# A state-space block's softplus computed by GpSimd instead of VectorE, in an attention, Mamba-2 and cross-attention kernel

## The chip, the cores and the metric

The kernel runs on all 8 cores of one Trainium2 chip. Each core handles half of one of the four batch rows, with no traffic between cores. The metric is the device time in microseconds of the slowest core. A core has five engines that each run their own instruction list in order: TensorE (PE, matmuls and weight loads), VectorE (DVE), ScalarE (ACT), GpSimd (POOL) and SyncE (SP, which issues DMAs). They meet only at semaphores: an instruction can wait until a counter has reached a value, and an engine whose next instruction waits does nothing else.

## The reference

Two layers run one after the other on x of shape (4, 1024, 256). The first is cross-attention with 16 heads over 77 context rows and a layer norm; the second is a Mamba-2 block with a residual and a second cross-attention of 8 heads. What matters here is the Mamba-2 block's step size dt, of 8 heads per token:

```
zxbcdt = _rms(x, norm_w) @ in_proj_w
dt    = softplus(zxbcdt[..., -8:] + dt_bias)
xBC   = silu(conv_b + sum(padded[:, k:k+L, :] * conv_w[:, k] for k in range(4)))
A     = -exp(A_log);  decay = exp(dt * A);  dbx = dt[..., None] * xh
h_t   = h_{t-1} * decay_t + dbx_t (x) B_t;   y_t = h_t . C_t
```

Softplus(v) is max(v, 0) + log(1 + exp(-|v|)). With e = exp(-|v|) and z = e / (e + 2) the logarithm is a series in odd powers of z, 2z (1 + z²/3 + z⁴/5 + ...), which is what the kernel computes, without a logarithm.

## The kernel before, in words

A core works through 8 tiles of 128 tokens: 4 that only bring the state up to date (tiles 0 to 3, `PRE`), and 4 whose output is kept. The work is a software pipeline written out by hand: `run_steps(iterations, blocks, ...)` goes through iterations 0 to 12 and in each through a list of (block, lag) pairs; block runs on tile i - lag. Each engine has such a list (`steps`, and `last_steps` for the final iterations), so what is queued behind what is that list's order. Nothing else reorders it.

In one iteration VectorE does for tile i the shift and normalisation of the first softmax (L772, L778, L884 to L893), for tile i - 1 the first layer norm (`y0_add` L806, the mean L808, `y0_scale` L816, `y0_norm` L821), and for tile i - 2 `hn_norm` (L857), `dt_in` (L906, L908: adds dt_bias and makes -|v|), the softplus of 15 steps `dt_out` (L918 to L941), and the 12 convolution taps of x (`conv`, L953). Of the 15 steps 6 stand behind the softmax's sums, and 9 stand between the taps, one behind each.

GpSimd does in iteration i: `h_scale` (tile i - 2), `state_tail` (i - 4), `halo` (i - 2, the three columns that the convolution needs from the tile before), `residual` (i - 1), `seg_in` (i - 3, from tile 4 on), `u_scale` (i - 4), `conv_bc` (i - 2: six operations L519 and L522, the taps of B and C), `x_weight` (i - 3, tiles 0 to 3: L485, L486) or `x_dt` (i - 3, tiles 4 to 7: L442), `y0_scale` (i - 1: L447, L449, the reciprocal standard deviation of the layer norm, made with a power of -0.5), `x2_scale`, `x_tail`. The reciprocal root is what `y0_norm` on VectorE waits for.

ScalarE does in its order, near the end of an iteration: `decay` (L638, which makes `cs_exp`), `b_move`, `x_weigh` (L622, eight operations, waits for `x_weight`; tiles 0 to 3), and then `y0_square` (L606, the variance that `y0_scale` waits for). TensorE's `attend0` (L1181) makes the sums that `y0_add` reads, and its `turn_hn` (L1189) opens the next tile's projections and waits for `hn_norm`.

So there is a ring through one iteration: `y0_norm` of tile t, its root mean square, `hn_norm`, the projections, `conv_in_bc` on ScalarE (L669, L672), `conv_bc` on GpSimd, `x_weight`, `x_weigh`, `y0_square`, `y0_scale`, `y0_norm` of tile t + 1. And there is one through VectorE's own list.

Of the kernel before, what the change touches and what calls it, by code (L numbers as in the profile page):

```python
# [168 lines left out]
def build(nc, a, out):  # L169
    ctx = ExitStack()  # L170
    with ctx:
        def sb(name, shape, dt=F32):
# [14 lines left out]
        gamma, beta, bo, dtb, a_neg, bounds = (  # L187
            rv[:, ROWS[n]] for n in ("gamma", "beta", "bo", "dt_bias", "A_log", "bounds"))
# [26 lines left out]
        mhalf = sb("mhalf", [P, 1])  # L215
# [5 lines left out]
        dts = sb("dts", [P, 6, HM])  # L221
        dt_a = sb("dt_a", [P, 2, 2, HM])
# [36 lines left out]
        dt_ps = ps[2][:, 256:256 + HM]  # L259
# [147 lines left out]
        def _(pool):  # L407
# [131 lines left out]
            pool.wait_ge(ld_small, 32)  # L539
            pool.wait_ge(consts, 4)  # L540
# [5 lines left out]
            last_steps = [(h_scale, 2), (state_tail, 4), (halo, 2), (seg_in, 3), (conv_bc, 2), (u_scale, 4), (x_dt, 3),  # L546
# [9 lines left out]
        def _(act):  # L556
# [208 lines left out]
        def _(dve):  # L765
# [138 lines left out]
            def dt_in(t):  # L904
                dve.wait_ge(dt_done, t + 1)
                dve.tensor_tensor(dts[:, 0, :], dt_ps, dtb, ALU.add).then_inc(dt_step, 1)  # L906
                dve.wait_ge(dt_step, 2 * t + 1)
                dve.scalar_tensor_tensor(dts[:, 1, :], dts[:, 0, :], -1.0, dts[:, 0, :], ALU.mult, ALU.min).then_inc(dt_step, 1)  # L908

            def dt_out(n, t):  # L910
                v, e, z, z2, q = (dts[:, m, :] for m in (0, 2, 3, 4, 5))
                dt, da = dt_a[:, t % 2, 0, :], dt_a[:, t % 2, 1, :]
                if n == 0:
                    dve.wait_ge(dt_exp, t + 1)
                else:
                    dve.wait_ge(softplus, (DT_STEPS - 1) * t + n)
                if n == 0:
                    i = dve.tensor_scalar(q, e, 2.0, None, ALU.add)  # L918
                elif n == 1:
                    i = dve.reciprocal(q, q)  # L920
                elif n == 2:
                    i = dve.tensor_tensor(z, e, q, ALU.mult)
                elif n == 3:
                    i = dve.tensor_tensor(z2, z, z, ALU.mult)
                elif n == 4:
                    i = dve.tensor_scalar(q, z2, 1.0 / 15, None, ALU.mult)
                elif n < 11:
                    i = dve.scalar_tensor_tensor(q, q, 1.0 / (23 - 2 * n), z2, ALU.add, ALU.mult)
                elif n == 11:
                    i = dve.scalar_tensor_tensor(q, q, 1.0, z, ALU.add, ALU.mult)  # L930
                elif n == 12:
                    i = dve.tensor_scalar(v, v, 0.0, None, ALU.max)
                elif n == 13:
                    if t > 1:
                        dve.wait_ge(dbx_ready, full(t - 1))
                        dve.wait_ge(weight_ready, min(t - 1, PRE))
                        dve.wait_ge(cs_done, t - 1)
                        dve.wait_ge(seg_ready, full(t - 1))
                    i = dve.scalar_tensor_tensor(dt, q, 2.0, v, ALU.mult, ALU.add)
                else:  # L940
                    dve.tensor_tensor(da, dt, a_neg, ALU.mult).then_inc(a_ready, 1)  # L941
                    return
                i.then_inc(softplus, 1)
# [14 lines left out]
            DT_FIRST = 6  # L958

            def dt_first(t):  # L960
                for n in range(DT_FIRST):
                    dt_out(n, t)
# [81 lines left out]
            for r, part in enumerate(bf16_parts(MASKED1, 3)):  # L1044
# [7 lines left out]
                     (next_state, 4), (bound_state, 3), (dt_in, 2), (s0_sums, 0), (dt_first, 2), (s0_norm, 0), (conv_x_first, 2),  # L1052
                     (gate_in, 2), (conv_x_rest, 2), (y0_add, 1), (y0_scale, 1), (causal, 3), (x2_add, 4), (y0_norm, 1), (mix, 3),
# [14 lines left out]
            for r in range(4):  # L1068
# [419 lines left out]
```

## Time and profile before

| what | us |
|---|---|
| three runs, median (lowest to highest) | 262.82 (261.57 to 264.63) |
| the profiled execution | 261.6 |
| its span on the slowest core, 7 (all cores: 253.4 to 259.9) | 259.9 |
| busy in the span: PE, DVE, ACT, POOL | 236.3, 195.6, 119.2, 95.2 |
| mean granted TensorE clock, core 7 (cores: 0.954 to 0.985 of full) | 0.954 |

The span is from a core's first instruction to its last; the execution's time holds 1.7 us beside it. A share of busy time is a mean over stages of different kinds. Rows of a timeline give start, length, engine, line, operation, output and inputs with their sizes; in square brackets stands the idle time of that engine just before, and whose instruction ended it. Where instructions on one engine overlap in the records, starts are compared with starts.

### The profile page before, as it was taken

The numbers are of one execution on the slowest core, as the hardware profiler recorded it, in microseconds if no ns is written. First come the engines' busy times: TensorE is split into PE (matmuls) and PEld (weight loads), VectorE is DVE, ScalarE is ACT, GpSimd is POOL, SyncE is SP. The second block draws the span as 40 slices with busy tenths as digits, with TensorE's granted clock in tenths as the row PEclk, the third lists the DMA queues.
The fourth block names the chain that finished last, engine by engine and source line by source line (L and its number), as shares of the span: only waits on it lengthen the run. The fifth ranks groups of instructions, "written<-read, shape, count | busy, mean of one in ns | idle before, by whom it ended". The sixth has DMA issues, their size and how long they took to land.

```text
span 259.9 us, 3885 instructions; the slowest of 8 cores (253.4 to 259.9 us)
## 1 busy us (share of the span) xinstructions
PE 236.3 (91%) x1197; PEld 182.4 (70%) x1197; DVE 195.6 (75%) x498; ACT 119.2 (46%) x335; POOL 95.2 (37%) x168
## 2 busy tenths in 40 slices
PE   8989699998969999999979969979988979999994
PEld 6976687767749857769667658567856758667773
DVE  5469373676977959989899889986888799966460
ACT  0084021426345468557665566237543753443511
POOL 8200070032425044346247276182666537121100
PEclk9999869999995999999999979988997999999999
DMA  4999910102010000010010000000000000000000
GB/s 78 296 242 316 254 34 3 42 0 43 0 42 3 1 23 23 0 42 3 1 42 1 20 3 0 0 23 1 0 3 0 1 0 4 20 0 21 3 20 20
DMA packets 10676, 10.56 MB, mean 41 GB/s; under 512 B 1824, under 2 KB 10016, under 8 KB 10656
## 3 DMA queue, kind: packets, MB, share of 16 engines
q1 hardware_dynamic: 10368, 10.27, 14.3%
q8 instruction: 10, 0.16, 0.3%
q10 hardware_dynamic: 288, 0.05, 0.1%
q14 instruction: 10, 0.08, 0.1%
HBM read 9.79 MB, written 0.52 MB: 40 GB/s over the span
## 4 chain that ended last, share of the span: by engine, by line
PE 39%; DVE 33%; issue 7%; SPq 6%; ACT 6%; DMA 5%; POOL 2%; DVEq 0%; POOLq 0%; ACTq 0%
DVE xbc L953 9%; PE ps L1181 8%; PE ps L1202 5%; PE ps L1164 5%; DMA wl<-in_Wq1T 5%; PE ps L1129 4%; SPq L398 3%; DVE sc L893 3%; PE ps L1174 2%; DVE sm L884 2%; PE ps L1311 2%; PE ps L1262 2%; DVE mx L772 2%; PE ps L1325 2%; PE ps L1353 1%
## 5 line engine op out<-in xcount | busy, mean ns | idle before, releaser
L1181 PE MATMUL ps<-vo,pT 128*128 128x256 f32 (+1 forms) x200 | 47.4, 384 | 1.0 <-ACT pT L569 1.0
L1181 PEld LDWEIGHTS ps<-vo,pT 128*128 128x128 f32 (+1 forms) x200 | 37.2, 193 | 8.4 <-issue 4.0
L953 DVE SCALAR_TENSOR_TENSOR xbc<-raw,cols,xbc 128x128 f32<-128x128 f32 x96 | 39.8, 429 | 1.1 <-ACT xbc L672 1.1
L1164 PE MATMUL ps<-qk,xT 128*128 128x462 f32 (+1 forms) x96 | 37.1, 508 | 0.6 <-DVE qk L1002 0.6
L1202 PEld LDWEIGHTS ps<-hnT,w_in 128*128 128x128 f32 x180 | 25.7, 222 | 7.2 <-issue 4.2
L1202 PE MATMUL ps<-hnT,w_in 128*128 128x128 f32 x180 | 27.7, 311 | 2.3 <-ACT qk L705 2.0
L1164 PEld LDWEIGHTS ps<-qk,xT 128*128 128x128 f32 x96 | 18.1, 190 | 13.6 <-issue 11.0
L563 ACT ACTIVATE sc<-sc 128x462 f32<-128x462 f32 (+1 forms) x32 | 16.4, 529 | 23.6 <-DVE sc L778 23.2
L447 POOL TENSOR_SCALAR st<-st 128x1 f32<-128x1 f32 x24 | 4.9, 205 | 55.5 <-ACT junk L606 21.6
L519 POOL TENSOR_TENSOR bc_part<-raw,cols 128x128 f32<-128x128 f32 (+1 forms) x24 | 13.4, 557 | 17.5 <-ACT xbc L672 16.3
L778 DVE TENSOR_TENSOR sc<-ps,mx 128x462 f32<-128x462 f32 (+1 forms) x32 | 17.9, 559 | 2.3
L772 DVE TENSOR_REDUCE mx<-ps 128x6 f32<-128x462 f32 (+1 forms) x32 | 17.6, 550 | 2.2 <-PE ps L1168 1.3
L672 ACT ACTIVATE xbc<-raw,cols 128x128 f32<-128x128 f32 x44 | 18.7, 484 | 0.5
L522 POOL TENSOR_TENSOR xbc<-xbc,bc_part 128x128 f32<-128x128 f32 (+1 forms) x24 | 17.6, 732 | 1.9
L569 ACT COPY pT<-ps 128x512 f32<-128x512 f32 (+1 forms) x28 | 12.9, 492 | 8.4 <-PE ps L1174 8.2
L1174 PEld LDWEIGHTS ps<-ident,sc 128*128 128x128 f32 (+1 forms) x100 | 12.3, 145 | 4.6 <-issue 2.9
L1174 PE MATMUL ps<-ident,sc 128*128 128x128 f32 (+1 forms) x100 | 15.2, 285 | 0.3
L526 POOL TENSOR_TENSOR xb<-xb,rv 128x256 f32<-128x256 f32 x8 | 5.9, 741 | 23.9 <-DMA xb<-in_x 23.9
L893 DVE TENSOR_TENSOR sc<-sc,sm 128x1232 f32<-128x1232 f32 x8 | 13.9, 1744 | 0.1
L449 POOL TENSOR_TENSOR st<-st,mhalf 128x1 f32<-128x1 f32 x24 | 13.2, 549 | 2.0
L884 DVE TENSOR_REDUCE sm<-sc 128x16 f32<-128x1232 f32 x8 | 11.5, 1432 | 1.4 <-ACT sc L563 1.4
L821 DVE SCALAR_TENSOR_TENSOR h<-hg,st,rv 128x256 f32<-128x256 f32 x8 | 4.6, 572 | 10.3 <-POOL st L449 10.3
(176 smaller groups left out, 471.2 us busy)
## 6 DMA issues: line engine op xcount, KB each, us to landing
w_in<-in_in_proj SPq DMA_DIRECT2D x1, 1288.0 KB, 14.9
wk<-in_Wk SPq DMA_DIRECT2D x4, 256.0 KB, 7.1
wqT<-in_WqT SPq DMA_DIRECT2D x2, 512.0 KB, 8.6
xT<-in_xT SPq DMA_DIRECT2D x8, 128.0 KB, 2.3
wv<-in_Wv SPq DMA_DIRECT2D x1, 1024.0 KB, 11.6
wo<-in_Wo SPq DMA_DIRECT2D x1, 1024.0 KB, 14.9
xb<-in_x SPq DMA_DIRECT2D x8, 128.0 KB, 2.2
w_out<-in_out_proj SPq DMA_DIRECT2D x1, 512.0 KB, 15.0
```

What stands on the lines that cost most here:

```text
L522: pool.tensor_tensor(x, x, bc_part[:, 0:c - JB, :], ALU.add).then_inc(bc_tap[k], 1)
L563: return act.activation(sc[:, h0 * SK:h1 * SK], sc[:, h0 * SK:h1 * SK], ACT.Exp)
L672: e = act.activation(xbc[:, t % 3, j, :], raw[:, j, HALO:], ACT.Identity, bias=cb[:, j:j + 1], scale=cw[:, j, HALO:TAPS])
L772: dve.tensor_reduce(mx[:, h0:h1], ps[g][:, 0:(h1 - h0) * SK].rearrange("p (h k) -> p h k", k=SK), axis=AX_X, op=ALU.max).then_inc(mxs[g], 1)
L778: dve.tensor_tensor(sc[:, h0 * SK:h1 * SK].rearrange("p (h k) -> p h k", k=SK), ps[g][:, 0:(h1 - h0) * SK].rearrange("p (h k) -> p h k", k ...
L884: dve.reduce_sum(sm0[:, :], sc0[:, t % 2, :].rearrange("p (h k) -> p h k", k=SK), AX_X).then_inc(s0_sum, 1)
L893: dve.tensor_tensor(s, s, sm0[:, :].unsqueeze(2).to_broadcast([P, H0, SK]), ALU.mult).then_inc(s0_prob, 1)
L953: i = dve.scalar_tensor_tensor(x, raw[:, j, k - 1:k - 1 + P], cw[:, j, k - 1:k], x, ALU.mult, ALU.add)
L1164: pe.matmul(ps[g][:, 0:w], xT[:, k, :], qk0[:, k, h0 * SK:h0 * SK + w], start=(k == 0), stop=False)
L1174: m = pe.transpose(dst[0:rows, i * P:(i + 1) * P], sc[:, k * P:k * P + rows], ident[:, :])
L1181: m = pe.matmul(acc, pT[0:rows, k, :], vo[0:rows, k * D:(k + 1) * D], start=(k == 0), stop=(k == len(kts) - 1))
L1202: m = pe.matmul(ps[6 + g][:, c:c + P], w_in[:, k, DI + j * P:DI + (j + 1) * P], hnT[:, k, :], start=(k == 0), stop=(k == KD - 1))
```

## The change

The 15 steps of the softplus move from VectorE to GpSimd, as two blocks: `dt_first`, 9 steps, behind `conv_bc` of the same tile, and `dt_rest`, 6 steps, behind `halo` of the next iteration. [...] The buffer `dts` gets two halves, as the value now lives into the next iteration. On VectorE the taps stand alone, and `gate_in` stands ahead of all 12 taps where it stood between the fourth and the fifth.

```diff
+SERIES = (2.0000000078777487, 0.6666631593507957, 0.40024853723539416, 0.27961418833618995, 0.281746572692005)
...
-        dts = sb("dts", [P, 6, HM])
+        dts = sb("dts", [P, 2, 6, HM])
...
             # GpSimd
+            DT_STEPS, DT_FIRST = 15, 9
+            def dt_out(n, t):
+                v, e, z, z2, q = (dts[:, t % 2, m, :] for m in (0, 2, 3, 4, 5))
+                dt, da = dt_a[:, t % 2, 0, :], dt_a[:, t % 2, 1, :]
+                if n == 0:
+                    pool.wait_ge(dt_exp, t + 1)
+                    i = pool.tensor_scalar(q, e, 2.0, None, ALU.add)
+                    ...
+                pool.wait_ge(softplus, (DT_STEPS - 1) * t + n)
+                if n == 1:
+                    i = pool.tensor_tensor(q, q, minus[:, :], ALU.pow)
+                elif n == 2:
+                    i = pool.tensor_tensor(z, e, q, ALU.mult)
+                elif n == 3:
+                    i = pool.tensor_tensor(z2, z, z, ALU.mult)
+                elif n == 4:
+                    i = pool.tensor_scalar(q, z2, SERIES[4], SERIES[3], ALU.mult, ALU.add)
+                elif n in (5, 7, 9):
+                    i = pool.tensor_tensor(q, q, z2, ALU.mult)
+                elif n in (6, 8, 10):
+                    i = pool.tensor_scalar(q, q, SERIES[(10 - n) // 2], None, ALU.add)
+                elif n == 11:
+                    i = pool.tensor_tensor(q, q, z, ALU.mult)
+                elif n == 12:
+                    i = pool.tensor_scalar(v, v, 0.0, None, ALU.max)
+                elif n == 13:
+                    ...
+                    i = pool.tensor_tensor(dt, q, v, ALU.add)
+                else:
+                    pool.tensor_tensor(da, dt, a_neg, ALU.mult).then_inc(a_ready, 1)
...
-            steps = [(h_scale, 2), (state_tail, 4), (halo, 2), (residual, 1), (seg_in, 3),
-                     (u_scale, 4), (conv_bc, 2), (x_weight, 3), (x_dt, 3), (y0_scale, 1), (x2_scale, 4), (x_tail, 3)]
+            steps = [(h_scale, 2), (state_tail, 4), (halo, 2), (dt_rest, 3), (residual, 1), (seg_in, 3),
+                     (u_scale, 4), (conv_bc, 2), (dt_first, 2), (x_weight, 3), (x_dt, 3), (y0_scale, 1), (x2_scale, 4), (x_tail, 3)]
...
             # VectorE
-                     (next_state, 4), (bound_state, 3), (dt_in, 2), (s0_sums, 0), (dt_first, 2), (s0_norm, 0), (conv_x_first, 2),
-                     (gate_in, 2), (conv_x_rest, 2), (y0_add, 1), ...
+                     (next_state, 4), (bound_state, 3), (dt_in, 2), (s0_sums, 0), (s0_norm, 0),
+                     (gate_in, 2), (conv_x, 2), (y0_add, 1), ...
```

On GpSimd, behind the taps of B and C in an iteration whose tile i - 3 is one of the first four. Before (`bc_part`, `xbc`: the taps; `ecs<-dt_a,ecs`: `x_weight`; `st`: `y0_scale`):

```order
L519 TENSOR_TENSOR bc_part<-raw,cols 128x128 [waits bc_tap2]
L522 TENSOR_TENSOR xbc<-xbc,bc_part 128x128 [waits bc_parts]
L485 TENSOR_TENSOR ecs<-dt_a,ecs 128x8 [waits a_ready,cs_exp]
L486 TENSOR_TENSOR ecs<-ecs 128x8
L447 TENSOR_SCALAR st<-st 128x1 [waits y0_var]
```

And now (L571 and L574 are the taps, L492 is `x_weight`):

```order
L574 TENSOR_TENSOR xbc<-xbc,bc_part 128x128 [waits bc_parts]
L508 TENSOR_SCALAR dts<-dts 128x8 [waits dt_exp]
L513 TENSOR_TENSOR dts<-dts,minus 128x8 [waits softplus]
L515 TENSOR_TENSOR dts<-dts 128x8 [waits softplus]
L517 TENSOR_TENSOR dts<-dts 128x8 [waits softplus]
L519 TENSOR_SCALAR dts<-dts 128x8 [waits softplus]
L521 TENSOR_TENSOR dts<-dts 128x8 [waits softplus]
L523 TENSOR_SCALAR dts<-dts 128x8 [waits softplus]
L521 TENSOR_TENSOR dts<-dts 128x8 [waits softplus]
L523 TENSOR_SCALAR dts<-dts 128x8 [waits softplus]
L492 TENSOR_TENSOR ecs<-dt_a,ecs 128x8 [waits a_ready,cs_exp]
```

Nine operations now stand between the last tap and `x_weight`, each waiting for the one before it; `y0_scale` stands behind them too.

On VectorE, between the softmax's sums and the layer norm, for a tile of the second four. Before:

```order
L888 RECIPROCAL sm<-sm 128x16 [waits s0_fix]
L918 TENSOR_SCALAR dts<-dts 128x8 [waits dt_exp]
L920 RECIPROCAL dts<-dts 128x8 [waits softplus]
L922 TENSOR_TENSOR dts<-dts 128x8 [waits softplus]
L924 TENSOR_TENSOR dts<-dts 128x8 [waits softplus]
L926 TENSOR_SCALAR dts<-dts 128x8 [waits softplus]
L928 SCALAR_TENSOR_TENSOR dts<-dts 128x8 [waits softplus]
L893 TENSOR_TENSOR sc<-sc,sm 128x1232 [waits s0_rec]
L953 SCALAR_TENSOR_TENSOR xbc<-raw,cols,xbc 128x128 [waits last_tap0]
L928 SCALAR_TENSOR_TENSOR dts<-dts 128x8 [waits softplus]
L953 SCALAR_TENSOR_TENSOR xbc<-raw,cols,xbc 128x128 [waits last_tap0]
```

And now (L946 is the normalisation, L997 `gate_in`, L972 the taps):

```order
L941 RECIPROCAL sm<-sm 128x16 [waits s0_fix]
L946 TENSOR_TENSOR sc<-sc,sm 128x1232 [waits s0_rec]
L997 SCALAR_TENSOR_TENSOR wk<-wk,ps 128x512 [waits z_tanh]
L972 SCALAR_TENSOR_TENSOR xbc<-raw,cols,xbc 128x128 [waits last_tap0] x4
L972 SCALAR_TENSOR_TENSOR xbc<-raw,cols,xbc 128x128 [waits tap1]
```

Six small operations are gone from ahead of the normalisation and nine from between the taps, and `gate_in` has moved ahead of the taps.

## Rows read from the trace of the kernel before

**Rows 1.** The page's head.

```profile
span 259.9 us, 3885 instructions; the slowest of 8 cores (253.4 to 259.9 us)
```

**Rows 2.** Timeline of VectorE, iteration 5: start, length, engine, line, operation, [idle before].

```profile
119.54 0.33 DVE L918 TENSOR_SCALAR dts<-dts 128x8 f32<-128x8 f32 x1
...
121.01 1.65 DVE L893 TENSOR_TENSOR sc<-sc,sm 128x1232 f32<-128x1232 f32 x1
...
123.04 0.15 DVE L928 SCALAR_TENSOR_TENSOR dts<-dts 128x8 f32<-128x8 f32 x1
123.12 0.34 DVE L953 SCALAR_TENSOR_TENSOR xbc<-raw,cols,xbc 128x128 f32<-128x128 f32 x1
...
125.95 0.87 DVE L953 SCALAR_TENSOR_TENSOR xbc<-raw,cols,xbc 128x128 f32<-128x128 f32 x3
126.73 0.41 DVE L806 SCALAR_TENSOR_TENSOR h<-ps,xb 128x256 f32<-128x256 f32 x1
...
128.99 0.48 DVE L821 SCALAR_TENSOR_TENSOR h<-hg,st,rv 128x256 f32<-128x256 f32 x1 [1.12 <-POOL st L449]
```

**Rows 3.** Timeline of GpSimd, the same iteration.

```profile
116.49 0.74 POOL L526 TENSOR_TENSOR xb<-xb,rv 128x256 f32<-128x256 f32 x1 [1.98 <-DMA xb<-in_x]
118.91 0.40 POOL L519 TENSOR_TENSOR bc_part<-raw,cols 128x128 f32<-128x128 f32 x1 [1.68 <-ACT xbc L672]
...
121.44 1.53 POOL L522 TENSOR_TENSOR xbc<-xbc,bc_part 128x128 f32<-128x128 f32 x1
124.96 0.33 POOL L485 TENSOR_TENSOR ecs<-dt_a,ecs 128x8 f32<-128x8 f32 x1 [1.99 <-ACT ecs L638]
125.25 0.38 POOL L486 TENSOR_TENSOR ecs<-ecs 128x8 f32<-128x8 f32 x1
128.07 0.19 POOL L447 TENSOR_SCALAR st<-st 128x1 f32<-128x1 f32 x1 [2.44 <-ACT junk L606]
128.34 0.55 POOL L449 TENSOR_TENSOR st<-st,mhalf 128x1 f32<-128x1 f32 x1
```

**Rows 4.** Timeline of ScalarE, the same iteration: `x_weigh` and `y0_square`.

```profile
125.37 1.75 ACT L622 ACTIVATE dbxt<-ps,ecs 128x64 f32<-128x64 f32 x8 [0.25 <-POOL ecs L485]
127.38 0.51 ACT L606 ACTIVATE junk<-h,st 128x256 bf16<-128x256 f32 x1 [0.26 <-DVE st L808]
```

**Rows 5.** Timeline of TensorE, the same iteration: the last sums of `attend0`.

```profile
121.12 2.76 PE L1181 MATMUL ps<-vo,pT 128*128 128x256 f32 x12
```

**Rows 6.** One line's instructions, L486: shortest, median and longest in ns.

```profile
L486 POOL TENSOR_TENSOR ecs<-ecs x4: 198/378/382, 90.5 to 144.6; 128x8 f32<-128x8 f32 x4
```

**Rows 7.** Groups by line of GpSimd: `x_weight`.

```profile
L485 POOL TENSOR_TENSOR ecs<-dt_a,ecs 128x8 f32<-128x8 f32 x4 | 1.3, 323 | 11.9 <-ACT ecs L638 11.9
```

**Rows 8.** Timeline of GpSimd, iterations 2 and 3.

```profile
73.13 0.19 POOL L447 TENSOR_SCALAR st<-st 128x1 f32<-128x1 f32 x1 [5.07 <-ACT junk L606]
...
90.09 0.43 POOL L485 TENSOR_TENSOR ecs<-dt_a,ecs 128x8 f32<-128x8 f32 x1 [5.91 <-ACT ecs L638]
```

**Rows 9.** Timelines of GpSimd and VectorE, iteration 7.

```profile
165.64 1.04 POOL L442 TENSOR_TENSOR wqT<-x_tok,dt_a 128x512 f32<-128x512 f32 x1 [4.41 <-ACT x_tok L611]
...
167.75 0.41 DVE L806 SCALAR_TENSOR_TENSOR h<-ps,xb 128x256 f32<-128x256 f32 x1
```

**Rows 10.** Timeline of GpSimd, iteration 8.

```profile
189.23 1.09 POOL L442 TENSOR_TENSOR wqT<-x_tok,dt_a 128x512 f32<-128x512 f32 x1
191.97 0.19 POOL L447 TENSOR_SCALAR st<-st 128x1 f32<-128x1 f32 x1 [1.66 <-ACT junk L606]
```

**Rows 11.** Timelines of VectorE and GpSimd, iteration 9 to 10, the last tile.

```profile
218.77 2.50 DVE L953 SCALAR_TENSOR_TENSOR xbc<-raw,cols,xbc 128x128 f32<-128x128 f32 x3
...
218.93 1.94 POOL L532 TENSOR_TENSOR seg<-tri,dt_a 128x1024 f32<-128x1024 f32 x1 [1.36 <-DVE dt_a L941]
```

**Rows 12.** Stages: us, busy of PE, PEld, DVE, ACT, POOL (instructions), TensorE's clock, DMA.

```profile
74.06:93.84 19.78, 17.40 (x81) 14.10 (x80) 14.54 (x47) 11.23 (x35) 5.53 (x14) 0.83 0.05 15
...
111.36:128.99 17.63, 17.19 (x93) 13.01 (x92) 15.85 (x47) 11.09 (x35) 7.76 (x15) 1.00 0.06 17
```

More of the change, by code:

```diff
@@ L494, in state_tail, with dt_first, dt_rest @@
                 pool.tensor_tensor(by_head(state), by_head(state), per_head(ecs[:, t % 2, 2, :]), ALU.mult).then_inc(state_decay, 1)
+            def dt_out(n, t):
[4 more added lines that the diff above has]
+                    i = pool.tensor_scalar(q, e, 2.0, None, ALU.add)
+                    i.then_inc(softplus, 1)
+                    return
+                pool.wait_ge(softplus, (DT_STEPS - 1) * t + n)
[16 more added lines that the diff above has]
+                elif n == 13:
+                    if t > 1:
+                        pool.wait_ge(dbx_ready, full(t - 1))
+                        pool.wait_ge(weight_ready, min(t - 1, PRE))
+                        pool.wait_ge(cs_done, t - 1)
+                        pool.wait_ge(seg_ready, full(t - 1))
+                    i = pool.tensor_tensor(dt, q, v, ALU.add)
+                else:
+                    pool.tensor_tensor(da, dt, a_neg, ALU.mult).then_inc(a_ready, 1)
+                    return
+                i.then_inc(softplus, 1)
+            def dt_first(t):
+                for n in range(DT_FIRST):
+                    dt_out(n, t)
+            def dt_rest(t):
+                for n in range(DT_FIRST, DT_STEPS):
+                    dt_out(n, t)
             def halo(t):
@@ L539, in _ @@
             pool.wait_ge(ld_small, 32)
+            pool.wait_ge(prep, 4)
             pool.wait_ge(consts, 4)
@@ L543, in _ @@
                 pool.tensor_scalar(skip[:, j, :], ident[:, :], dk[:, j:j + 1], None, ALU.mult).then_inc(skip_ready, 1)
[L544 to L546 removed]
+            steps = [(h_scale, 2), (state_tail, 4), (halo, 2), (dt_rest, 3), (residual, 1), (seg_in, 3),
+                     (u_scale, 4), (conv_bc, 2), (dt_first, 2), (x_weight, 3), (x_dt, 3), (y0_scale, 1), (x2_scale, 4), (x_tail, 3)]
+            last_steps = [(h_scale, 2), (state_tail, 4), (halo, 2), (dt_rest, 3), (seg_in, 3), (conv_bc, 2), (u_scale, 4), (dt_first, 2), (x_dt, 3),
                           (x2_scale, 4), (x_tail, 3)]
@@ L905, in dt_in @@
                 dve.wait_ge(dt_done, t + 1)
-                dve.tensor_tensor(dts[:, 0, :], dt_ps, dtb, ALU.add).then_inc(dt_step, 1)
+                dve.wait_ge(a_ready, max(t - 1, 0))
+                dve.tensor_tensor(dts[:, t % 2, 0, :], dt_ps, dtb, ALU.add).then_inc(dt_step, 1)
                 dve.wait_ge(dt_step, 2 * t + 1)
[L908 to L943, printed above, removed]
+                dve.scalar_tensor_tensor(dts[:, t % 2, 1, :], dts[:, t % 2, 0, :], -1.0, dts[:, t % 2, 0, :], ALU.mult, ALU.min).then_inc(dt_step, 1)
             def conv(n, t):
@@ L955, in conv @@
                     i.then_inc(tap[k], 1)
[L958 to L962, printed above, removed]
             def conv_x_first(t):
@@ L1051, in _ @@
             steps = [(from_state, 4), (conv_out, 3), (s0_shift_first, 0), (hn_norm, 2), (gate, 4), (s0_shift_rest, 0),
-                     (next_state, 4), (bound_state, 3), (dt_in, 2), (s0_sums, 0), (dt_first, 2), (s0_norm, 0), (conv_x_first, 2),
-                     (gate_in, 2), (conv_x_rest, 2), (y0_add, 1), (y0_scale, 1), (causal, 3), (x2_add, 4), (y0_norm, 1), (mix, 3),
+                     (next_state, 4), (bound_state, 3), (dt_in, 2), (s0_sums, 0), (s0_norm, 0),
+                     (gate_in, 2), (conv_x, 2), (y0_add, 1), (y0_scale, 1), (causal, 3), (x2_add, 4), (y0_norm, 1), (mix, 3),
                      (xn_norm, 4)]
```

16 lines of the change are left out of this document (8 added, 8 removed).

## The prediction, as it was put on record before the changed kernel ran

> **What bounds the kernel now.** The page's head gives the span to shorten, 259.9 us [rows 1]; the profiled execution took 261.6. I then read one iteration of the loop, the fifth, engine by engine, because the change sits in the loop. One run of `y0_norm` to the next takes 17.63 us there [rows 12], and the reader should look at what each engine waits for in it.
>
> VectorE is the first candidate. From the first softplus step at 119.54 to the layer norm's addition at 126.73 it goes from one instruction to the next [rows 2], while TensorE had the sums ready at 123.88 (121.12 + 2.76) [rows 5]: the addition comes 2.85 us late, through VectorE's own list. Its one wait is the 1.12 us for the reciprocal root from GpSimd [rows 2].
>
> The second candidate is a ring through GpSimd and ScalarE, and it is almost as tight. The taps of B and C begin when ScalarE's `xbc` is there and end at 122.97; GpSimd then waits 1.99 us for `cs_exp` and does `x_weight` at 124.96 [rows 3]; ScalarE's eight operations take from 125.37 to 127.12, and `y0_square` starts at 127.38, after only 0.26 us of waiting for VectorE [rows 4]; then follow the root on GpSimd, 128.07 to 128.89 [rows 3], and `y0_norm` at 128.99 [rows 2]. So x_weight may come later by 0.26 us before the next layer norm does, and GpSimd has 1.99 us free ahead of it. Together 2.25 us is all that this ring has to give, and VectorE getting faster cannot move `y0_square` by more than the 0.26.
>
> **What leaves VectorE.** The first six steps stand between 119.54 and 121.01: 1.47 us. The other nine stand between taps, and a tap follows such a step 0.08 us after its start (123.04, 123.12), where the taps' own spacing stays as it is: nine times 0.08 is 0.7 us [rows 2]. So about 2.2 us of VectorE's list per tile, 17 us over eight tiles, if nothing else ended the wait. The last three taps without a step take 0.78 us from 125.95 to 126.73, 0.26 each [rows 2].
>
> **What a step costs on GpSimd.** A product of this very shape, 128x8, takes 0.198 us alone and 0.378 us in the median [rows 6], the longer ones where VectorE runs taps beside it (125.25, 0.38) [rows 3]. Each step waits for the one before: the square root's two dependent instructions show 0.08 us between end (128.26) and start (128.34) [rows 3]. So a plain step costs 0.28 us at least and 0.46 us beside the taps. VectorE's taps now begin earlier and run beside the same steps, so I take half of each, 0.37 us: eight plain steps make 2.96 us.
>
> The same happens to larger ones: the last tap of B and C takes 1.53 us and ends only after VectorE's normalisation (121.01 to 122.66) [rows 2, 3]. The Trainium skill, "SBUF — State Buffer", section "Who interferes with whom", states that a VectorE instruction with two SBUF inputs and a GpSimd instruction that reads SBUF exclude each other, and that the second to issue blocks until the first is done. By that rule every step that meets a tap pays, and the eight would be 3.7 us; by the shortest row alone they would be 2.2.
>
> The ninth is the power of -1 on 128x8, which no row shows. A power on 128x1 takes 0.55 us, where the plain operation before it on the same column takes 0.19 [rows 3]. Low end: 0.55, if the extra is paid once per instruction. High end: 0.35 for each of eight columns and 0.20, 3.0 us. I take 0.9, near the low end, because one column and eight cost a plain operation the same (0.19 and 0.198) [rows 3, 6], but above it, because the power has to be worked out for all eight. With its wait, 0.98. The block of nine is then **3.9 us, between 2.9 and 6.8**.
>
> The other six steps, `dt_rest`, cost 1.7 to 2.8 us behind `halo`. What hides them are two idle stretches in front of what follows: 1.98 us ahead of `residual`, which waits for a load, and 1.68 us ahead of the taps [rows 3], together 3.66. From tile 4 on `seg_in` comes later by them, and TensorE reads it at the iteration's end. I cost them at nothing. If that cover is gone, the taps start up to 0.8 us later and the ring closes so much later. The new wait on `a_ready` in `dt_in` is met one iteration before. The added wait on `prep` and one more fill of eight columns lie in the prologue, where GpSimd waits anyway; nothing.
>
> **The sum, iteration by iteration.**
> - Iteration 2: no `x_weight` yet. GpSimd idles 5.07 us before `y0_scale` [rows 8]; the nine steps fill 3.9 of it. VectorE offers 2.2 us, of which 1.1 can pass: -1.1 (ends -2.1 and +1.7).
> - Iteration 3: `x_weight` waits 5.91 us for `cs_exp` [rows 8], so the block is hidden; and ScalarE's eight operations hold `y0_square` whatever VectorE does: 0 (to +0.9).
> - Iterations 4 to 6: of the 11.9 us that `x_weight` waits in all [rows 7], 5.9 are iteration 3's; the other three have 2.0 each, as in iteration 5. Late by 3.9 - 2.25 = 1.7 us each: +5.1 (ends +1.9 and +13.5).
> - Iteration 7: `x_dt` waited 4.41 us [rows 9], which holds 3.9 us; but the normalisation now starts 2.1 us sooner, before the taps of B and C have ended, and holds them up, about 1.1 us (1.53 as against the 0.40 of another of the taps' operations [rows 3]). The layer norm's addition (167.75) [rows 9] comes 1.8 us sooner, and the root behind `x_dt` lets about 1.0 through: -1.0 (ends -1.8 and +1.1).
> - Iteration 8: `x_dt` follows the taps without a wait, and GpSimd idles only 1.66 us before `y0_scale` [rows 10]: 3.9 - 1.66, +2.3 (ends +1.2 and +5.1). That `gate_in` now stands ahead of all taps adds nothing beyond this, as VectorE then waits for the root.
> - Iterations 9 and 10: the last tile's taps took 2.50 us for three, held up by `seg_in`, which itself waited 1.36 us for the softplus [rows 11]. Without the small steps the taps end sooner, but six steps on GpSimd stand ahead of `seg_in`, which then holds up the next two-input operation. I take -1.0 (ends -2.2 and 0).
>
> Together **+4.3 us** (ends -3 and +22). The profiled execution's 261.6 would become 265.9; the median of the three runs, 262.8, lies 1.2 us above it and would become 267.1. I forecast **266.5 us**.
>
> **The rivals.**
> - *VectorE's relief carries (faster).* If a step costs 0.28 and the power 0.55, the block is 2.9 us, the ring loses 0.6 in iterations 4 to 6, and iterations 2, 7, 9 and 10 give their full ends: -3.0, about 259. It decides from a block of about 3.2 us down, where gains and losses cancel. For it: VectorE's unbroken list [rows 2]. Against: the median of 378 ns beside the taps [rows 6], and the ring's slack of 2.25 us, which is less than even the cheapest block. 0.17.
> - *Gains and losses cancel.* A block of 3.2 to 3.5 us, or half-hidden costs elsewhere: 261 to 264. 0.17.
> - *The power costs by the column.* At 3.0 us the block is 6.0: +3.8 in iterations 4 to 6, +4.4 in 8, and iterations 2 and 7 give nothing: about +16, 278. No row speaks against it but the plain operations'. 0.14.
> - *The clock falls.* While TensorE waits longer for `hn_norm` in iterations 4 to 6, its clock may fall, as it did in iteration 3: mean 0.83, between its levels of 1.2 and 2.4 GHz, where iteration 5 has 1.00; that stage took 19.78 us against 17.63 [rows 12]. Up to 2.1 us in each of one or two of them on top of the sum: 268 to 271. 0.12.
> - The forecast itself, 264 to 269: 0.40.
>
> **How the numbers follow.** 1% of 262.8 is 2.6 us, about what a measurement of this kernel can tell from no change. Faster, below 260.2, holds the first rival but a tenth of its cases: 0.15. Within 1%, 260.2 to 265.4: the second rival and a quarter of the forecast's cases: 0.28. Slower: the rest, 0.57. The range leaves out the lower third of the first rival and all but the lower third of the power's: 259 to 275, 0.15 outside. The cases of slower alone span 265.4 to 278.
>
> **What would show it.** In the changed profile VectorE should have no softplus rows, `y0_norm` should wait 2 us and more for GpSimd where it waited 1.12, and `x_weight` should start without any idle time before it in iterations 4 to 6. The nine steps' first and last start give the block; the power's row decides the third rival. Wrong would be the forecast if `x_weight` still idles there, if `y0_square` still follows VectorE and not `x_weigh`, or if the block measures under 3.2 us.

## The result: 2.6% slower, about twice the forecast change

| what | before | changed |
|---|---|---|
| median of six runs, us (lowest to highest) | 263.27 (261.2 to 264.63) | 268.52 (267.73 to 270.37) |
| profiled execution, us | 261.6 | 268.58 |
| its span on core 7, us (all cores) | 259.9 (253.4 to 259.9) | 266.9 (259.5 to 266.9) |
| busy DVE, POOL | 195.6, 95.2 | 179.6, 135.1 |

The ratio is 1.026, with a 95% interval of 1.021 to 1.031. The forecast, 266.5 us, is 1.2% above the median of before: the direction, the range and the mechanism in iterations 4 to 6 held, but the change came to 2.6%, 5.25 us between the medians and 7.0 between the spans of core 7, where the sum said 4.3. In some executions the cores of one die ran at a lower clock and took longer: the ratios leave these out, and where a run had few others, its times below are those of the others, or of the other die's cores.

The page of the changed kernel, its head, first row of busy time, and shares of the chain of waits by engine; the last row is the same shares before:

```profile
span 266.9 us, 3895 instructions; the slowest of 8 cores (259.5 to 266.9 us)
PE 241.1 (90%) x1197; PEld 185.4 (69%) x1197; DVE 179.6 (67%) x378; ACT 119.1 (45%) x335; POOL 135.1 (51%) x289
PE 34%; POOL 25%; DVE 10%; ACT 10%; issue 9%; SPq 7%; DMA 4%; POOLq 0%; DVEq 0%; ACTq 0%
...
PE 39%; DVE 33%; issue 7%; SPq 6%; ACT 6%; DMA 5%; POOL 2%; DVEq 0%; POOLq 0%; ACTq 0%
```

VectorE lost 16 us of work and GpSimd gained 40; GpSimd, busy half of the time, now makes 25% of the chain, where it made 2%. Iteration 5 shows how. GpSimd's timeline, answering to [rows 3] (start, length, engine, line, operation; idle before and releaser in brackets):

```profile
123.79 0.45 POOL L574 TENSOR_TENSOR xbc<-xbc,bc_part 128x128 f32<-128x128 f32 x1
124.21 0.28 POOL L508 TENSOR_SCALAR dts<-dts 128x8 f32<-128x8 f32 x1
124.57 1.67 POOL L513 TENSOR_TENSOR dts<-dts,minus 128x8 f32<-128x8 f32 x1
126.32 0.22 POOL L515 TENSOR_TENSOR dts<-dts 128x8 f32<-128x8 f32 x1
126.62 0.20 POOL L517 TENSOR_TENSOR dts<-dts 128x8 f32<-128x8 f32 x1
...
128.08 0.32 POOL L523 TENSOR_SCALAR dts<-dts 128x8 f32<-128x8 f32 x1
128.38 0.20 POOL L492 TENSOR_TENSOR ecs<-dt_a,ecs 128x8 f32<-128x8 f32 x1
```

`x_weight` (L492) waits for nothing any more, where it had 1.99 us of idle time: the block stands right ahead of it. ScalarE's and VectorE's timelines in the same iteration, answering to [rows 2, 4]:

```profile
128.66 1.75 ACT L675 ACTIVATE dbxt<-ps,ecs 128x64 f32<-128x64 f32 x8 [1.48 <-POOL ecs L492]
130.25 0.56 ACT L659 ACTIVATE junk<-h,st 128x256 bf16<-128x256 f32 x1
```

```profile
123.37 3.89 DVE L972 SCALAR_TENSOR_TENSOR xbc<-raw,cols,xbc 128x128 f32<-128x128 f32 x12
127.18 0.42 DVE L859 SCALAR_TENSOR_TENSOR h<-ps,xb 128x256 f32<-128x256 f32 x1
...
131.93 0.49 DVE L874 SCALAR_TENSOR_TENSOR h<-hg,st,rv 128x256 f32<-128x256 f32 x1 [3.61 <-POOL st L456]
```

VectorE has no softplus rows left, is done early and waits 3.61 us for the root, where it waited 1.12. The layer norm's square (L659) follows `x_weigh` (L675) directly: the ring through GpSimd has closed, as the prediction described it.

The stretches from one `y0_norm` to the next, in us. "After" and "before" are core 7, on which the sum was made; in brackets the median over the eight cores of each profile, made from the starts of the same row on each core.

| stretch | before | after | measured change, core 7 | forecast |
|---|---|---|---|---|
| start to the first | 56.27 | 55.57 | -0.70 | 0 |
| iteration 2 | 17.79 (17.94) | 17.33 (17.33) | -0.46 | -1.1 |
| 3 | 19.78 (19.39) | 19.94 (18.94) | +0.16 | 0 |
| 4 | 17.52 (17.53) | 19.23 (19.23) | +1.71 | +1.7 |
| 5 | 17.63 (17.63) | 19.86 (19.57) | +2.23 | +1.7 |
| 6 | 19.68 (19.69) | 21.37 (21.37) | +1.69 | +1.7 |
| 7 | 21.33 (21.34) | 20.17 (20.17) | -1.16 | -1.0 |
| 8 | 22.90 (22.90) | 25.41 (25.41) | +2.51 | +2.3 |
| last y0_norm to the end | 66.98 (66.98) | 67.98 (67.96) | +1.00 | -1.0 |
| sum | | | +7.0 | +4.3 |

The first stretch lies between 49.8 and 56.6 us on the sixteen cores of the two profiles, so its -0.70 says nothing of the change. The sum is 2.7 us short. The largest miss is the last row, 2.0 us; iteration 2 adds 0.6 and iteration 5 adds 0.5.

### The profile page after: what moved, and what is told of

Read it like the earlier page. It is cut to its first block, busy times and chain, and to the rows that moved or that the text cites. A ratio compares the mean times of both kernels' runs of the same rounds, so it can differ in the third digit from the quotient of the medians.

```text
span 266.9 us, 3895 instructions; the slowest of 8 cores (259.5 to 266.9 us)
## 1 busy us (share of the span) xinstructions
PE 241.1 (90%) x1197; PEld 185.4 (69%) x1197; DVE 179.6 (67%) x378; ACT 119.1 (45%) x335; POOL 135.1 (51%) x289
## 4 chain that ended last, share of the span: by engine, by line
PE 34%; POOL 25%; DVE 10%; ACT 10%; issue 9%; SPq 7%; DMA 4%; POOLq 0%; DVEq 0%; ACTq 0%
PE ps L1192 6%; POOL xbc L574 6%; POOL bc_part L571 5%; POOL dts L513 4%; PE ps L1213 4%; DMA wl<-in_Wq1T 4%; PE ps L1140 3%; SPq L402 3%; PE ps L1175 3%; PE ps L1322 3%; ACT dbxt L675 2%; PE ps L1273 2%; ACT xbc L725 2%; POOL st L456 2%; PE ps L1185 2%
## 5 line engine op out<-in xcount | busy, mean ns | idle before, releaser
L1192 PE MATMUL ps<-vo,pT 128*128 128x256 f32 (+1 forms) x200 | 48.0, 388 | 1.0 <-ACT pT L622 1.0
L972 DVE SCALAR_TENSOR_TENSOR xbc<-raw,cols,xbc 128x128 f32<-128x128 f32 x96 | 36.1, 435 | 4.2 <-ACT xbc L725 3.6
L1213 PEld LDWEIGHTS ps<-hnT,w_in 128*128 128x128 f32 x180 | 26.6, 228 | 8.5 <-issue 5.7
L1213 PE MATMUL ps<-hnT,w_in 128*128 128x128 f32 x180 | 28.4, 316 | 2.2 <-ACT qk L758 2.0
L571 POOL TENSOR_TENSOR bc_part<-raw,cols 128x128 f32<-128x128 f32 (+1 forms) x24 | 15.4, 642 | 17.4 <-ACT xbc L725 16.1
L574 POOL TENSOR_TENSOR xbc<-xbc,bc_part 128x128 f32<-128x128 f32 (+1 forms) x24 | 17.5, 728 | 1.9
L590 POOL TENSOR_SCALAR w_in<-w_in 128x1024 f32<-128x1024 f32 x1 | 2.8, 2795 | 24.8 <-DMA w_in<-in_in_proj 24.8
L513 POOL TENSOR_TENSOR dts<-dts,minus 128x8 f32<-128x8 f32 x8 | 13.5, 1689 | 0.7
```

The lines of the kernel that those rows point to most:

```text
L513: i = pool.tensor_tensor(q, q, minus[:, :], ALU.pow)
L571: pool.tensor_tensor(bc_part[:, 0:c - JB, :], raw[:, JB:c, k - 1:k - 1 + P], cw[:, JB:c, k - 1:k].to_broadcast([P, c - JB, P]), ALU.mult). ...
L574: pool.tensor_tensor(x, x, bc_part[:, 0:c - JB, :], ALU.add).then_inc(bc_tap[k], 1)
L972: i = dve.scalar_tensor_tensor(x, raw[:, j, k - 1:k - 1 + P], cw[:, j, k - 1:k], x, ALU.mult, ALU.add)
L1192: m = pe.matmul(acc, pT[0:rows, k, :], vo[0:rows, k * D:(k + 1) * D], start=(k == 0), stop=(k == len(kts) - 1))
L1213: m = pe.matmul(ps[6 + g][:, c:c + P], w_in[:, k, DI + j * P:DI + (j + 1) * P], hnT[:, k, :], start=(k == 0), stop=(k == KD - 1))
```

## The experiments

Each run differs from the changed kernel by the edit shown, unless another kernel is named. Two theories stood at the start. *Ring*: what the block of steps is late by in front of `x_weight`, `x_dt` or the root reaches the next layer norm one to one. *Exclusion*: GpSimd's steps and VectorE's taps hold each other up, and that, not the place in the list, is the loss.

**The reciprocal back on VectorE, 13 steps on GpSimd.**

The sum `e + 2` and its reciprocal stand on VectorE again, behind the softmax's sums.

```diff
-                for n in range(DT_FIRST):
+                for n in range(2, DT_FIRST):
...
+            def dt_inverse(t):
...
+                dve.tensor_scalar(q, e, 2.0, None, ALU.add).then_inc(inverse, 1)
...
+                dve.reciprocal(q, q).then_inc(inverse, 1)
```

> Two of the 15 steps, the sum e + 2 and its reciprocal, go back to VectorE (their old place); the other 13 stay on GpSimd. Ring theory (what counts is how long GpSimd's block behind the taps of B and C is against the 2.25 us that the ring has free): seven plain steps are about 2.0 us, so iterations 4 to 6 lose nothing and take 17.3 to 17.6 us (4 and 5) from one layer norm to the next; iteration 8 loses 0.4 instead of 2.5; about 262, between 260 and 264, or 6 to 7 us under the changed kernel. Rival, exclusion (the steps and VectorE's taps get in each other's way, and the number of GpSimd steps counts): 13 of 15 steps are left, so at most 1 us is won back, 267 to 268.

Measured: 255.3 us (253.15 to 256.92), ratio to before 0.970 (0.958 to 0.981). It is faster than both kernels, and by more than the ring theory's 262. Iteration 5 on core 2, VectorE's timeline with the two steps that came back, and the busy time of the engines in that iteration (columns: stretch, its length, busy time and count of PE, PEld, DVE, ACT, POOL, granted clock, DMA share, GB/s):

```profile
116.91 0.32 DVE L963 TENSOR_SCALAR dts<-dts 128x8 f32<-128x8 f32 x1
117.27 0.20 DVE L965 RECIPROCAL dts<-dts 128x8 f32<-128x8 f32 x1
```

```profile
108.73:125.94 17.21, 17.14 (x92) 12.83 (x91) 14.80 (x34) 10.95 (x35) 10.37 (x28) 1.00 0.07 17
```

The reciprocal is 0.20 us on VectorE and the power 1.67 on GpSimd. The other seven steps of the block take 2.1 us, and iteration 5 takes 17.21 us, of which TensorE is busy 17.14 without a wait: what is left is TensorE's work, and neither GpSimd's block nor VectorE's list. That is 0.4 below the kernel before. The medians over the cores show where the rest of the gain lies: against before, iterations 2 and 7 and the last stretch give 1.24, 1.65 and 1.65 us and iteration 3 gives 2.6 (0.4 against those cores of before whose clock stayed at 1.00 there), while iteration 8 loses 0.7. So VectorE's relief does carry once the ring does not take its place.

**The power twice.** A second power into a spare buffer, 16 steps, ten of them in the block.

```diff
+                elif n == 2:
+                    i = pool.tensor_tensor(spare[:, :], e, minus[:, :], ALU.pow)
```

> A second power of the same shape, whose result nothing reads, stands behind the first in the block. Ring theory: block 6.05 us instead of 4.3, so 1.75 more in each of iterations 2, 4, 5, 6, 7 and 8 and about 0.8 in 3: 11 us more, 278 to 281. Exclusion: the power meets VectorE only where taps remain, so 1.75 in two or three iterations: 271 to 274.

Measured: 285.16 us, ratio 1.079 (1.064 to 1.093), above both expectations. The groups of GpSimd (busy us, mean ns | idle before):

```profile
L513 POOL TENSOR_TENSOR dts<-dts,minus 128x8 f32<-128x8 f32 x8 | 13.5, 1692 | 0.7
L515 POOL TENSOR_TENSOR spare<-dts,minus 128x8 f32<-128x8 f32 x8 | 13.4, 1670 | 0.6
```

With its gap the second power adds 1.75 us, eight of them 14 us. From the first `y0_norm` to the end the changed kernel takes 210.3 us in the median over the cores, this one 224.2 to 225.3 on cores 0, 1, 6 and 7 (the other four had a low clock in the last stretch): 14 to 15 us more. GpSimd's time is paid one to one, and 271 to 274 us, what exclusion gave, is out. The ring theory's own 278 to 281 was too low: iteration 3, which it had at 0.8, pays 1.8 in the median, and the last stretch, which it had at nothing, takes 1.3 us more on the cores with the least.

**Two steps ahead of x_weight, seven behind x_dt.**

```diff
-    ... (dt_first, 2), (x_weight, 3), (x_dt, 3), (y0_scale, 1) ...
+    ... (dt_first, 2), (x_weight, 3), (x_dt, 3), (dt_mid, 2), (y0_scale, 1) ...   # dt_first: 2 steps, dt_mid: 7
```

> The same 15 steps on GpSimd in the same order, but only the first two (sum and power, 2.05 us) stand ahead of x_weight and x_dt; the next seven stand behind these, ahead of y0_scale, where GpSimd waited 2.44 us for ScalarE. Ring theory: nothing is late in iterations 4 to 6 (17.3 to 17.7 us each for 4 and 5); iterations 2, 7, 8 and the end as in the changed kernel: about 263, between 261 and 265. Exclusion: the same number of operations beside the same taps, 267 to 270.

Measured: 261.07 us, ratio 1.000 (0.994 to 1.006). Iterations 4, 5 and 6 take 17.15, 17.22 and 19.25 us (medians): the same 15 steps, and the whole loss of those iterations is gone: the seven now stand where GpSimd waited for ScalarE ahead of the root. Iteration 8, which has no such idle time, wins nothing: it takes 25.4 us on the two cores with a granted clock of 0.93, as in the changed kernel, and 27.02 on the six with 0.87.

**The series left out.** Twelve of the 15 steps are absent, so the softplus is not computed.

> Left out: the series, that is 12 of the 15 steps (dt is max(v, 0) + e); three steps stay on GpSimd behind halo, none behind the taps, none on VectorE. This prices VectorE's relief alone. Ring theory: in iterations 4 and 5 y0_square follows x_weigh with 0.26 us to spare, so they take 17.2 to 17.5 us, hardly less than the 17.5 and 17.6 of before; gains only in iterations 2, 7 and the end: 255 to 259. Rival (VectorE's list bounds the loop): 2.2 us in each of eight iterations, 245 to 248.

Measured: 253.61 and 255.53 us. Iterations 4 and 5 take 17.16 and 17.24 us, as with the reciprocal on VectorE. Less GpSimd work than that buys nothing there; this is the floor, and VectorE's list as the bound, 245 to 248 us, is out.

**The power replaced by a product.** The reciprocal is left out, the 15 steps stay.

```diff
-                    i = pool.tensor_tensor(q, q, minus[:, :], ALU.pow)      # minus holds -1
+                    i = pool.tensor_tensor(q, q, minus[:, :], ALU.mult)     # minus holds 0.17, a constant near the inverse
```

> The changed kernel with the power of -1 replaced by a plain product with a constant (the reciprocal is left out); all 15 steps stay on GpSimd. If the one power instruction (1.67 us) is what the block has too much, the block is 2.8 us; iterations 4 and 5 take 17.2 to 17.9 us instead of 19.2 and 19.9, the eighth interval falls by 1.5 us, the end to 65.3 to 66.6 us: about 260 us (258.5 to 262). If it is the number of steps on GpSimd, or dt_rest and TensorE's clock, the power takes away at most its excess over the forecast of 0.9 us, in four iterations: 265 to 267 us.

Measured: 257.37 us, ratio 0.986 (0.979 to 0.994): faster than before. GpSimd in iteration 5, on core 3:

```profile
119.18 0.28 POOL L508 TENSOR_SCALAR dts<-dts 128x8 f32<-128x8 f32 x1
119.54 0.27 POOL L513 TENSOR_TENSOR dts<-dts,minus 128x8 f32<-128x8 f32 x1
...
121.86 0.23 POOL L523 TENSOR_SCALAR dts<-dts 128x8 f32<-128x8 f32 x1
122.05 0.20 POOL L492 TENSOR_TENSOR ecs<-dt_a,ecs 128x8 f32<-128x8 f32 x1
```

This gives the ring's price. The block of iteration 4, from its first start to its last end, and the median length of that iteration less the 17.53 us of before: 2.90 us and +0.33 here, 4.28 and +1.70 in the changed kernel, 5.88 and +3.32 with two powers. The difference is 2.57, 2.58 and 2.56 us. In these three kernels iteration 4 pays in full what the block has above 2.57 us.

**The nine steps last in the last iterations.** In `last_steps` alone they stand behind `x2_scale`.

```diff
-    ... (u_scale, 4), (dt_first, 2), (x_dt, 3), (x2_scale, 4), (x_tail, 3)]
+    ... (u_scale, 4), (x_dt, 3), (x2_scale, 4), (dt_first, 2), (x_tail, 3)]
```

> The changed kernel, but in the last iterations alone (9 and later) the nine steps stand behind x2_scale and no longer ahead of x_dt. If the nine steps eat up VectorE's relief in iteration 9 (in the changed kernel xn_norm waits 1.11 us for the root behind x_dt), the stretch from the eighth y0_norm to the end falls from 68.0 us to 66.0 to 67.0, and the time from 268.5 to about 267 us. If only dt_rest ahead of seg_in costs there, the stretch stays at 67.9 to 68.1 and the time at 268.5 us.

Measured: 266.4 us, ratio 1.019 (1.014 to 1.025). The last stretch is 66.58 us in the median and 66.60 on core 7, with 65.1 to 68.0 over the cores. The root that `xn_norm` waits for came late in the changed kernel; GpSimd and VectorE there on core 7, in iteration 9:

```profile
216.81 0.24 POOL L508 TENSOR_SCALAR dts<-dts 128x8 f32<-128x8 f32 x1
...
221.31 1.04 POOL L449 TENSOR_TENSOR wqT<-x_tok,dt_a 128x512 f32<-128x512 f32 x1
...
223.32 1.12 DVE L848 TENSOR_SCALAR xn<-x,st 128x256 f32<-128x256 f32 x1 [1.11 <-POOL st L456]
```

and in this run:

```profile
218.00 1.04 POOL L449 TENSOR_TENSOR wqT<-x_tok,dt_a 128x512 f32<-128x512 f32 x1 [1.95 <-ACT x_tok L664]
...
221.35 0.41 DVE L848 TENSOR_SCALAR xn<-x,st 128x256 f32<-128x256 f32 x1
```

The wait of 1.11 us is gone, and 1.4 us with it. The spread over the cores goes with TensorE's clock, as the next section shows.

**Half of dt_rest left out in the last iterations.** Three of the six steps ahead of `seg_in`.

> The changed kernel; in the last iterations alone three of dt_rest's six steps are left out (the last three of the series, so that part of the softplus is missing for two tiles), and seg_in comes 0.9 us sooner there. If the lateness of seg_in has a price (conv_out beside it takes 2.49 us in iteration 9 and 1.73 in iteration 10, where iteration 10 before took 0.96), the stretch from the eighth y0_norm to the end falls from 67.9 us to 66.3 to 67.2, and the time to about 267.5 us. If dt_rest costs nothing there, as the forecast had it, the stretch stays at 67.8 to 68.0 and the time at 268.5 us.

Measured, on cores 0 to 3: 68.09, 66.47, 67.94 and 67.96 us for the last stretch, the changed kernel's values. So the second of the two cases came out, and the price that I looked for did not show. VectorE in iterations 9 and 10, core 3:

```profile
216.36 4.76 DVE L979 SCALAR_TENSOR_TENSOR xbc<-raw,cols,xbc 128x128 f32<-128x128 f32 x8
...
222.03 0.96 DVE L861 SCALAR_TENSOR_TENSOR xbc<-th,xbc 128x768 f32<-128x768 f32 x1
```

`conv_out` (L861) does get back to 0.96 us, but `seg_in`, now earlier, falls on the eight taps: 4.76 us, where they took 3.13 in the changed kernel. It held up the two-input operation that it met in either place, so its place buys nothing here.

**The order of iteration 8.** GpSimd's `conv_bc` ahead of `u_scale`, `gate_in` between the fourth and the fifth tap, in iteration 8 alone.

```diff
+    early = [x for x in steps if x[0] is not conv_bc]
+    early.insert([x[0] for x in early].index(u_scale), (conv_bc, 2))
+    run_steps(REST[-1:], early, whole_only, carried_only)
...
+    run_steps(REST[-1:], steps[:n] + [(conv_x_first, 2), (gate_in, 2), (conv_x_rest, 2)] + steps[n + 2:], whole_only, {next_state})
```

> The changed kernel; in iteration 8 alone conv_bc stands ahead of u_scale on GpSimd and gate_in again between the fourth and the fifth tap on VectorE. If GpSimd's list bounds that iteration (it sat 4.73 us ahead of u_scale while the input of conv_bc was ready), it falls from 25.4 us to 21 to 23: about 265 us (264 to 266.5). If TensorE or ScalarE bounds it, it stays at 24.8 or more: 268 us.

Measured: 262.38 us, ratio 1.004 (1.000 to 1.008). Iteration 8 falls to 21.54 us in the median, and the end to 66.53, more than I expected of it: all but about 1 us of the change is given back. The clock behind the last layer norm is 1.00 on all eight cores here. The two edits were made together, so their shares are open. In the changed kernel GpSimd sat idle ahead of `u_scale`, and then had no idle time up to the root:

```profile
187.44 0.19 POOL L454 TENSOR_SCALAR st<-st 128x1 f32<-128x1 f32 x1 [4.73 <-ACT junk_u L711]
...
192.64 0.28 POOL L508 TENSOR_SCALAR dts<-dts 128x8 f32<-128x8 f32 x1
...
196.81 1.04 POOL L449 TENSOR_TENSOR wqT<-x_tok,dt_a 128x512 f32<-128x512 f32 x1
197.94 0.19 POOL L454 TENSOR_SCALAR st<-st 128x1 f32<-128x1 f32 x1
```

**The same GpSimd order in the kernel before.** Is that gain a part of the change?

> The kernel before, with conv_bc ahead of u_scale on GpSimd in iteration 8 alone. If the order of iteration 8 helps only where the nine steps stand on GpSimd, the eighth interval stays at 22.5 to 23 us (24.5 on cores whose clock fell) and the time at 263 us. If it is a reserve that the kernel before has too (conv_bc and the taps then no longer run beside each other), the interval falls to 20.5 to 22 us and the time to about 261.5 us (260.5 to 262.5).

Measured, on its profiled execution: iteration 8 is 22.42 us on five cores and 20.78 on three, where it was 24.53 and 22.90; the end is 67.38 to 67.42, 0.4 longer. It is a reserve of about 1.7 us that the kernel before has too. Two executions took 261.15 and 259.72 us, beside one of before at 260.16; that is too few to compare.

**Both: the reciprocal on VectorE and the new order of iteration 8.**

> e + 2 and its reciprocal on VectorE, 13 steps on GpSimd, and the order of iteration 8 as in the run before. If GpSimd's list bounds iteration 8, it falls from 23.6 to 25.2 us to 21 to 22.5: about 253 us (251.5 to 254.5). If not: 255 us as without the new order.

Measured: 251.95 us (248.58 to 254.08), ratio 0.957 (0.949 to 0.966), the shortest median of all. Once more:

> The kernel with e + 2 and its reciprocal on VectorE and the new order of iteration 8 once more, in five rounds for a narrower interval. If its first result stands: 250 to 254 us, ratio to before 0.95 to 0.965. If that was a matter of the runs it was compared with: 254 to 256 us, 0.965 to 0.98.

Measured: 250.89 to 252.63 us in four executions, so the time stands; no ratio could be made. Iteration 8 takes 22.43 us in the median of the first profile and 20.90 of the second, where 21 to 22.5 was expected.

## Why the forecast was right in direction and too small

**The ring, right, and two terms of it off.** The prediction gave the block 3.9 us and the ring 2.25 of slack. Measured are 4.28 and 2.57: the forecast had each 0.3 to 0.4 too small, and the errors cancel to 1.7 in iterations 4 and 6, which is luck. Inside the block two more cancel. The power costs 1.67 us, not 0.9:

```profile
L513 POOL TENSOR_TENSOR dts<-dts,minus 128x8 f32<-128x8 f32 x8 | 13.5, 1689 | 0.7
L456 POOL TENSOR_TENSOR st<-st,mhalf 128x1 f32<-128x1 f32 x24 | 13.5, 562 | 2.0
```

Between 0.56 and 1.69 us lie seven columns, an estimate of 0.16 us each if the cost grows evenly; two shapes, with different exponents (-0.5 and -1), do not show that it does. By this estimate the rival "power by the column" was half right, as it said 0.35. And a plain step costs 0.30 with its gap, not 0.37: the eight take 2.44 us of the 4.19 in iteration 5 (less the power's 1.67 and 0.08). The rows after 126 us above show why: taps run on VectorE until 127.2 and the steps beside them still take 0.20 to 0.22. The 0.38 us of [rows 6] was read at 125.25 before, where taps alternated with the small softplus steps on VectorE; the change takes those steps away, and beside the taps alone no plain step of the changed kernel takes more than 0.31. The taps did not pay either: during the power's 1.67 us they start 0.26 to 0.38 us apart, as in the kernel without the series, where nothing runs beside them. The Trainium skill ("SBUF — State Buffer", "Who interferes with whom") states that a VectorE instruction with two SBUF inputs contends with a GpSimd instruction that reads SBUF; the prediction made 3.7 us for the eight of it, and the measurement, 2.44, differs. For larger operations this case agrees with it (taps of 4.76 us beside `seg_in` where they took 3.13).

**Iterations 9 and 10, the step that failed: -1.0 forecast, +1.0 measured.** I listed the steps that leave VectorE and the six that stand ahead of `seg_in`, and forgot that the block of nine runs in iteration 9 too, ahead of `x_dt` and of the root that `xn_norm` needs. With the steps behind `x2_scale` 1.4 us come back; that part is shown by the run with the nine steps last. The other part is TensorE's clock. The stretch behind the last `y0_norm` on core 7, changed kernel and before (columns as above):

```profile
198.88:200.88 2.00, 1.04 (x9) 0.86 (x8) 2.00 (x4) 0.51 (x2) 1.92 (x4) 0.97 0.00 0
200.88:202.88 2.00, 2.00 (x12) 2.00 (x12) 1.00 (x2) 0.00 (x0) 1.83 (x5) 0.50 0.00 0
202.88:204.88 2.00, 2.00 (x7) 1.09 (x6) 0.77 (x2) 1.38 (x3) 1.50 (x9) 0.50 0.00 0
204.88:206.88 2.00, 1.94 (x7) 1.26 (x7) 1.81 (x1) 0.67 (x3) 1.87 (x1) 0.50 0.00 0
```

```profile
194.90:196.90 2.00, 1.85 (x17) 1.61 (x16) 1.21 (x3) 0.11 (x1) 1.83 (x5) 1.00 0.00 0
196.90:198.90 2.00, 1.50 (x4) 0.70 (x4) 1.58 (x3) 1.95 (x5) 2.00 (x3) 0.67 0.00 0
198.90:200.90 2.00, 2.00 (x9) 1.63 (x8) 2.00 (x3) 0.00 (x0) 0.35 (x1) 0.50 0.00 0
```

```profile
200.02 3.02 PE L1322 MATMUL ps<-wqT,seg 128*128 128x64 f32 x16 [0.96 <-DVE seg L904]
```

The clock is granted at half (1.2 GHz of 2.4) for nearly seven us from 2 us behind the layer norm on, where before it was so for a good three us, from 4.7 us on. The 16 products that follow the wait took 2.00 us before and take 3.02. What it costs is seen across the cores. In the changed kernel six cores have this low clock behind the last layer norm and end 67.9 to 68.4 us after it; cores 2 and 4 stay at 1.00 there and end 66.46 and 66.48 us after it, but had a longer stretch of low clock within iteration 8, which took 27.06 and 27.08 us where the other six have 24.8 to 25.4. So each core loses about 1.5 us in one place or the other. Before, cores 2, 4, 5 and 7 had the low clock behind the last layer norm and the other four did not, and all eight ended 67.0 us after it: there it was free. A low clock that was free became one that counts.

The run with the nine steps last holds the two parts apart. Its cores 2, 3, 4 and 7 all have 25.4 us in iteration 8; core 3 keeps a clock of 1.00 behind it and ends 65.10 us after it, the others have 0.95 in the mean and end after 66.57 to 66.60. The last stretch on cores 2 and 3 (columns as above):

```profile
191.95:258.52 66.57, 59.89 (x303) 45.13 (x301) 41.34 (x87) 26.36 (x73) 28.09 (x54) 0.95 0.03 9
...
192.85:257.95 65.10, 57.20 (x303) 42.75 (x301) 41.14 (x87) 26.49 (x73) 28.77 (x54) 1.00 0.03 9
```

So the clock is worth 1.5 us and the nine steps 1.4, with either clock (68.0 to 66.6, 66.5 to 65.1). Without both the last stretch would take 65.1, 1.9 less than before: the relief that I forecast at 1.0 was there, and these two, which the sum had at nothing, cost 2.9. No run sets the clock by itself, and why it falls where it does no run tells.

**Iteration 8, right.** +2.51 against +2.3: `x_dt` follows the block without idle time and the root follows it, as the rows of the order of iteration 8 show. That `gate_in` ahead of the taps adds nothing was not tried alone.

**Iteration 5.** +2.23 on core 7 is 1.7 and the rival of the falling clock: the granted clock of that stretch is 0.91. Cores 0, 5, 6 and 7, all at 0.91, took 19.79 to 19.90 us, the other four 19.25 to 19.36, three of them at 1.00; core 3 had 0.91 too and took 19.25, so a low clock does not cost the same wherever it falls. I had given this rival 0.12; it came with half a microsecond, not two.

**Iteration 2.** -0.46 against -1.1. The block was to be hidden in 5.07 us of idle time ahead of the root, but it ends at 71.88 us and the root starts at once:

```profile
71.65 0.23 POOL L523 TENSOR_SCALAR dts<-dts 128x8 f32<-128x8 f32 x1
71.96 0.19 POOL L454 TENSOR_SCALAR st<-st 128x1 f32<-128x1 f32 x1
```

With the power as a product this iteration takes 16.71 us in the median, 0.6 less. The cover of 5.07 us was measured from the old time of the layer norm's addition; the relief that I booked as a gain made the cover shorter.

**Iteration 3.** 0 was right on core 7 for a reason that I did not state. The 5.91 us that `x_weight` waited [rows 8] came with a low clock. On core 3 before, whose clock stayed at 1.00, it waited 1.89 us and the iteration took 17.21; on core 0 of the changed kernel, at 1.00 too, the block leaves no idle time and it takes 18.94. The block was hidden only where TensorE was slow before, so the 0 is luck; between cores at 1.00 the iteration loses 1.7, as the next three do.

**Iteration 7 and dt_rest.** -1.16 against -1.0, right. The six steps ahead of `residual` cost nothing in iterations 4 to 6, as forecast: with the nine moved out of the way (the split), iterations 4 and 5 reach the floor with all six in place, and iteration 6 comes to 19.25, below the 19.69 of before (18.88 without the series).

**The rival "VectorE's relief carries"** named its condition, a block of about 3.2 us or less. With a block of 2.90 us the kernel is 1.4% faster than before, with 2.1 it is 3.0% faster. The condition was right; one instruction, the power, decided which side of it the change came to lie on.

**What the prediction passed over.** It looked for the bound of iteration 5 in VectorE's list and in the ring. TensorE was busy 17.19 of the 17.63 us there [rows 12], so no relief elsewhere could give that iteration more than about 0.4, and the runs above end at 17.21 to 17.24.

## To carry to other kernels

A block of small operations moved to an engine with idle time is paid by what it has above the idle time ahead of the next operation that somebody waits for; measure that time where the change makes other things earlier, and in every iteration in which the block runs, the last ones too. Price each kind of operation in the block by itself: here eight of nine were cheap, and the ninth took 1.67 us where the other engine needs 0.20. With it the kernel lost 2.6%; with it and the sum ahead of it on VectorE it gained 3%. A price read beside other work holds only while that work stays: here the change took it away. Where a layer norm's wait gets longer, look at the granted clock behind it.

## What the hardware showed that was not expected

A power on GpSimd takes 0.56 us for one column and 1.69 for eight, while plain products take 0.20 us for eight and plain scalar operations 0.19 for one. Small GpSimd steps beside VectorE's taps were not lengthened (0.20 to 0.22 us), and the taps were not by the power beside them; but a 128x1024 product on GpSimd lengthened eight taps from 3.13 to 4.76 us. And a stretch of TensorE's low clock that cost nothing from 4.7 us behind a layer norm on cost about 1.5 us from 2 us on.
